# Attention scores and maxima written in two column groups of 64, with TensorE's middle rows as a loop and a reordered front

**Profile.** One profiled execution on the slowest core, in us unless ns is written; L12 is line 12 of the kernel. 1 busy time (PEld: TensorE's weight loads), 2 busy tenths in 40 slices (PEclk: granted clock), 3 DMA queues, 4 the chain that ended last, 5 costly groups with the idle time before them and its releaser, 6 DMA issues.

```text
span 1217.9 us, 15337 instructions
## 1 busy us (share of the span) xinstructions
PE 1159.4 (95%) x5916; PEld 489.8 (40%) x5916; DVE 818.7 (67%) x1173; ACT 682.7 (56%) x1257; POOL 193.8 (16%) x144
## 2 busy tenths in 40 slices
PE   5999779999999999999999999999999999999998
PEld 5753336666666522232233322223322223422323
DVE  6479723333343788888877888887788888688812
ACT  4665331111111377776765767766576776567785
POOL 2525643444432200010000001000001000000000
PEclk9999989999999999999999999999999999999999
DMA  6744694777331103223031350330404213011001
GB/s 223 196 136 146 204 269 109 161 161 156 105 100 18 18 1 53 36 53 53 9 45 23 66 88 1 52 53 2 87 2 87 41 13 54 1 36 36 1 2 35
DMA packets 69032, 89.25 MB, mean 73 GB/s; under 512 B 9760, under 2 KB 52256, under 8 KB 68832
## 3 DMA queue, kind: packets, MB, share of 16 engines
q1 hardware_dynamic: 61584, 75.37, 28.1%
q0 software_dynamic: 7376, 12.92, 4.8%
HBM read 58.34 MB, written 29.52 MB: 72 GB/s over the span
## 4 chain that ended last, share of the span: by engine, by line
PE 82%; DVE 11%; ACT 2%; issue 1%; DMA 1%; POOL 1%; SPq 1%; ACTq 0%; DVEq 0%; POOLq 0%
PE PS L1447 19%; PE PS L1338 18%; PE PS L1486 17%; PE PS L1408 9%; PE PS L1424 8%; DVE marks L1003 5%; PE PS L1224 2%; PE PS L1379 2%; ACT expP L777 2%; PE PS L1344 1%; PE PS L1396 1%; DVE arena L853 1%; DVE arena L982 1%; DMA qkbuf<-qk 1%; PE PS L1206 1%
## 5 line engine op out<-in xcount | busy, mean ns | idle before, releaser
L1003 DVE TENSOR_REDUCE marks<-PS 128x1 f32<-128x1024 f32 x512 | 605.0, 1219 | 193.5 <-PE PS L1338 102.6
L777 ACT ACTIVATE expP<-PS 128x512 f32<-128x512 f32 x1024 | 531.6, 602 | 257.7 <-PE PS L1486 255.6
L1447 PE MATMUL PS<-expP,Vg 128*17 128x512 f32 x2048 | 269.5, 598 | 1.0 <-ACT expP L777 0.6
L1338 PE MATMUL PS<-arena 96*128 96x512 bf16 x512 | 153.7, 381 | 6.2 <-DVE marks L1003 6.2
L1486 PE MATMUL PS<-qkbuf 99*128 99x512 bf16 x512 | 157.3, 381 | 1.0 <-ACT expP L777 1.0
L1486 PE MATMUL PS<-arena 99*128 99x512 bf16 x512 | 155.2, 381 | 2.2 <-ACT expP L777 2.2
L750 ACT ACTIVATE arena<-PS,arena 128x512 f32<-128x512 f32 x64 | 44.0, 687 | 191.1 <-PE PS L1408 191.1
L1338 PE MATMUL PS<-qkbuf 96*128 96x512 bf16 x448 | 134.5, 381 | 7.8 <-DVE marks L1003 5.7
L1408 PE MATMUL PS<-arena,expP 128*128 128x512 f32 x256 | 121.8, 598 | 0.0
L1424 PE MATMUL PS<-expP,arena 128*128 128x256 f32 x512 | 114.2, 379 | 0.0
L537 POOL COPY Vg<-V 128x544 f32<-128x544 f32 x16 | 10.7, 712 | 643.9 <-PE PS L1447 643.9
(11 more groups left out here) (183 smaller groups left out, 798.0 us busy)
## 6 DMA issues: line engine op xcount, KB each, us to landing
expP<-fc SPq DMA_DIRECT2D x16, 1024.0 KB
qkbuf<-qk SPq DMA_DIRECT2D x96, 128.0 KB, 5.6
arena<-qk SPq DMA_DIRECT2D x96, 128.0 KB, 5.8
qk<-arena SPq DMA_DIRECT2D x16, 384.0 KB, 3.6
qk<-arena SPq DMA_DIRECT2D x16, 336.0 KB, 2.9
qkbuf<-x SPq DMA_DIRECT2D x8, 512.0 KB, 8.8
table<-qkbuf POOLq DMA_DIRECT2D x8, 512.0 KB, 7.5
acc<-expP SPq DMA_DIRECT2D x8, 512.0 KB, 3.0
```

Source lines behind the costliest of these rows:

```text
L777: nc.scalar.activation(expP[:, p % RING * PAIRS_KT + i // G4, i % G4, :], PS[:, score_bank(g, tile, last), :], ACT.Exp, scale=SCALE).then_ ...
L1003: return nc.vector.tensor_reduce(nmax[:, which, n], PS[:, bank:bank + 2, :].rearrange("p b k -> p (b k)"), AX.X, ALU.max, negate=True)
L1338: ins = mm(PS[:, bank + half, :], q[:, j, qt * P:(qt + 1) * P], k[:, j, half * 512:(half + 1) * 512], start=True, stop=True)
L1447: ins = mm(PS[LO * j:LO * j + VW, PVB, :], Vg[:, g % 2, kt, j, :], expP[:, p % RING * PAIRS_KT + i // G4, j, :], start=kt == 0, stop=kt == ...
```

**Old kernel.**

| | before |
|---|---|
| time, median of 3 runs (lowest to highest) | 1219.45 us (1219.16 to 1223.66) |
| the profiled execution: time, span of the profile | 1219.8 us, 1217.9 us |
| PE, DVE, ACT, POOL busy over the span | 1159.4, 818.7, 682.7, 193.8 us |
| PE, DVE, ACT busy in 200 us of attention (600 to 800) | 195.56, 161.22, 135.29 us |
| PE's granted clock: whole span; 150 to 200 us | 0.994; 0.90 |
| products for maxima in attention | 512 + 448 matmuls, mean 381 ns |
| score tiles | 1,024 matmuls, mean 381 ns |
| value products | 2,048 matmuls (two for each float32 product), mean 598 ns |

**Reference program.**

```python
# attention branch; _rope turns the channels with tables of cos and sin
ct_q = x @ Wd_q_w + Wd_q_b
query = heads(ct_q @ Wu_q_w + Wu_q_b) + heads(_rope(ct_q @ Wq_r_w + Wq_r_b, cos, sin))
ct_kv = x @ Wd_kv_w + Wd_kv_b
key = heads(ct_kv @ Wu_k_w + Wu_k_b) + heads(_rope(x @ Wk_r_w + Wk_r_b, cos, sin))
value = heads(ct_kv @ Wu_v_w + Wu_v_b)
attn = jnp.einsum('bhqd,bhkd->bhqk', query, key) / scale
attn = jax.nn.softmax(attn, axis=-1)
out = jnp.einsum('bhqk,bhkd->bhqd', attn, value)
out = out.transpose(0, 2, 1, 3).reshape(b, s, d_model) @ Wo_w + Wo_b

# expert branch
scores = (jnp.tanh(xf @ gate_w.T) + 1.0) * 0.5
vals, idx = jax.lax.top_k(scores.T, 512)
y = _layernorm(xf[flat_idx].reshape(512, 8, 256), ln_gamma, ln_beta)
h = jax.nn.gelu(jnp.einsum('knd,nfd->knf', y, fc1s) + b1s, approximate=True)
o = (jnp.einsum('knf,ndf->knd', h, fc2s) + b2s) * vals.T[:, :, None]
out = xf.at[flat_idx].add(o.reshape(4096, 256))

# whole
xn = _layernorm(x, axis=-1)
x = x + attention(xn) + experts(xn)
```

**Change tried.**

- In attention each score tile and each product for the maxima is made by two matmuls of 64 stationary columns each, into partitions 0 to 63 and 64 to 127 of the same bank (`in_groups`), with the same moving operand. The experts' own maxima (`first_max` and the uses with `n is None`) keep one matmul of 128 columns. The values stay in four groups of 32.
- TensorE's program for sequences 1 and 2 is a hardware loop instead of unrolled code.
- The front: the raw weights are loaded and folded first; the factor that multiplies the one-hot table (`tiles`) is a bf16 table that GpSimd fills; the step that combines two parts of the index on VectorE is now done by accumulating two matmuls; the load of the first expert's weights waits for the gathered rows of expert 0 and not for the index table; the second gather is issued earlier; the maxima of expert 0 stand in its second layer rather than its first; the rows of the next expert are turned one slice later.

```diff
     parts = [np.eye(P), same, same & (i[:, None] < i[None, :]), np.tile(np.arange(LO), (P, 1)), i[:, None],
-             i[:, None] % (E // 2) == np.arange(E // 2)[None, :], i[:, None] // (E // 2) == np.arange(LO)[None, :]]
+             i[:, None] % (E // 2) == np.arange(E // 2)[None, :], i[:, None] // (E // 2) == np.arange(LO)[None, :],
+             P * (i[:, None] // (E // 2) == np.arange(LO)[None, :])]
     tables = [np.concatenate([np.tile(t[:, j % 2 * CH:(j % 2 + 1) * CH], (2, 1)) for j in range(4)]) for t in rope_tables()]
...
         Vg = sb("Vg", [P, 2, KT, G4, VW])
+        tiles = Vg[:, :, :, :, :].rearrange("p a k h d -> p (a k h d)")[:, 0:NT * HI * E // 4].bitcast(BF16).rearrange("p (t n) -> p t n", t=NT)
         marks = sb("marks", [P, RUN])
...
+            sp.dma_start(raw[:, 0:8 * D + 5 * P], folds).then_inc(s["raw_in"], 16)
+            sp.dma_start(col[:, :], cols).then_inc(s["raw_in"], 16)
             load_x(0)
             sp.dma_start(consts[:, 0:FIXED], const[:, 0:FIXED]).then_inc(s["const_in"], 16)
-            load_x(1)
-            load_x(2)
-            sp.dma_start(raw[:, 0:8 * D + 5 * P], folds).then_inc(s["raw_in"], 16)
-            sp.dma_start(col[:, :], cols).then_inc(s["raw_in"], 16)
-            load_x(3)
+            for c in range(1, 4):
+                load_x(c)
             sp.dma_start(w_gate[:, :, :], gate.rearrange("(k p) e -> p k e", p=P)).then_inc(s["gate_in"], 16)
...
                 store_parts(k)
-            sp.wait_ge(s["tok_ready"], 1)
+            store_parts(10)
+            sp.wait_ge(s["got_in0"], 64)
             load_expert(0, 0)
-            for k in range(10, 12):
-                store_parts(k)
+            store_parts(11)
             store_h0(0)
...
                 nc.gpsimd.dma_start(table[:, D:ROW].rearrange("(t p) e -> p t e", p=P), wtok[:, :, :]).then_inc(s["wcol_out"], 16)
-            for k in range(11):
+            nc.gpsimd.tensor_copy(tiles[:, :, :], ramp[:, 0:NT].unsqueeze(2).broadcast_to([P, NT, HI * E // 2])).then_inc(s["tiles_done"], 1)
+            for k in range(8):
+                third_parts(k)
+            pool.wait_ge(s["hi_done_oh"], 2)
+            for k in range(8, 11):
                 third_parts(k)
...
             head_low(0)
+            gather(1)
             third_parts(13)
...
             third_parts(15)
-            gather(1)
             for e in range(E):
...
             normalise_high(0)
+            act.wait_ge(s["folded"], 3)
+            nc.scalar.activation(w_q[:, :, :].rearrange("p k d -> p (k d)"), PS[:, 4, :], ACT.Copy).then_inc(s["w_done"], 1)
+            nc.scalar.activation(w_v[:, :, :].rearrange("p k d -> p (k d)"), PS[:, 6, :], ACT.Copy).then_inc(s["w_done"], 1)
             normalise_high(1)
...
             normalise_high(3)
-            act.wait_ge(s["folded"], 3)
-            nc.scalar.activation(w_q[:, :, :].rearrange("p k d -> p (k d)"), PS[:, 4, :], ACT.Copy).then_inc(s["w_done"], 1)
-            nc.scalar.activation(w_v[:, :, :].rearrange("p k d -> p (k d)"), PS[:, 6, :], ACT.Copy).then_inc(s["w_done"], 1)
             copy_xnT(2)
...
+            sum_weights()
             statistics(0)
...
             normalise_low(1)
-            sum_weights()
+            fold_weights()
             statistics(3)
...
             normalise_low(3)
-            fold_weights()
             statistics(5)
...
             remainders(8)
+            remainders(9)
             for c in range(2):
...
             last.then_inc(s["oh_done"], 1)
-            remainders(9)
             dve.wait_ge(s["oh_done"], 1)
+            dve.wait_ge(s["tiles_done"], 1)
             for half in range(2):
                 nc.vector.tensor_tensor(out=oh_hi[:, half, :, 1, :, :].rearrange("p t l e -> p t (l e)"), in0=oh[:, half, :, :, :].rearrange("p t l e -> p t (l e)"),
-                                        in1=ramp[:, 0:NT].unsqueeze(2).broadcast_to([P, NT, HI * E // 2]), op=ALU.mult).then_inc(s["hi_done_oh"], 1)
+                                        in1=tiles[:, :, :], op=ALU.mult).then_inc(s["hi_done_oh"], 1)
             remainders(10)
+            dve.wait_ge(s["tok_ready"], 1)
+            nc.vector.tensor_tensor(out=tok, in0=PS[:, 2, 0:E * 2 * HI].rearrange("p (h w e) -> p h w e", h=2, e=E // 2),
+                                    in1=own_expert.unsqueeze(1).unsqueeze(1).broadcast_to([P, 2, 2 * HI, E // 2]), op=ALU.mult).then_inc(s["tok_done"], 1)
             remainders(11)
-            dve.wait_ge(s["tok_ready"], 1)
-            chain(nc.vector.tensor_tensor(out=tok, in0=PS[:, 2, 0:E * 2 * HI].rearrange("p (h w e) -> p h w e", h=2, e=E // 2),
-                                          in1=own_expert.unsqueeze(1).unsqueeze(1).broadcast_to([P, 2, 2 * HI, E // 2]), op=ALU.mult))
-            nc.vector.scalar_tensor_tensor(out=token, in0=tok[:, :, HI:2 * HI, :], scalar=float(P), in1=tok[:, :, 0:HI, :],
-                                           op0=ALU.mult, op1=ALU.add).then_inc(s["tok_done"], 1)
             dve.wait_ge(s["idx_ready"], 1)
...
                 chain.start(2 * e + done)
+                if e == 0:
+                    norm_rows(1, 0, 1)
                 for i in range(PER_EXPERT):
+                    if e == 0 and i == 2:
+                        yT_out(1)
                     dve.wait_ge(s["side_ready"], e * PER_EXPERT + i + 1)
                     max_into(0, bass.ds(e * PER_EXPERT + i, 1), 6).then_inc(s["side_done"], 1)
-                if more:
+                if e > 0 and more:
                     norm_rows(e + 1, h + cc, 1 - cc)
                     yT_out(e + 1)
-                else:
+                if not more:
                     run_side(lead_uses, MAXES, lead_bank, NG - 1, None)
...
+            fold()
+            pe.wait_ge(s["const_in"], 16)
             turn_xn(0)
             turn_xn(1)
-            fold()
+            value_tile(0)
             turn_xn(2)
             turn_xn(3)
-            value_tile(0)
             turn_xn(4)
...
                 for half in range(2):
-                    last = mm(PS[LO * q:LO * (q + 1), 2, half * 16:half * 16 + 16], fold_experts,
-                              token[:, half, 4 * q:4 * q + 4, :].rearrange("p l e -> p (l e)"), start=True, stop=True)
+                    for w, weights in enumerate((fold_experts, fold_tiles)):
+                        last = mm(PS[LO * q:LO * (q + 1), 2, half * 16:half * 16 + 16], weights,
+                                  tok[:, half, w * HI + 4 * q:w * HI + 4 * q + 4, :].rearrange("p l e -> p (l e)"), start=w == 0, stop=w == 1)
             last.then_inc(s["idx_ready"], 1)
...
+            def in_groups(bank, rows, at, moving):
+
+                for q in range(2):
+                    part = slice(64 * q, 64 * (q + 1))
+                    ins = mm(PS[part, bank, :], rows[:, at + part.start:at + part.stop], moving, start=True, stop=True)
+                return ins
+
             def side_use(u, count, bank, g, n, done):
...
                     for half in range(2):
-                        ins = mm(PS[:, bank + half, :], q[:, j, qt * P:(qt + 1) * P], k[:, j, half * 512:(half + 1) * 512], start=True, stop=True)
+                        moving = k[:, j, half * 512:(half + 1) * 512]
+                        if n is None:
+                            ins = mm(PS[:, bank + half, :], q[:, j, qt * P:(qt + 1) * P], moving, start=True, stop=True)
+                        else:
+                            ins = in_groups(bank + half, q[:, j, :], qt * P, moving)
                 elif u[0] == "neg":
...
                     last.then_inc(s["hT_ready"], 1)
-                    first_max(h, cc, f // 2, f % 2)
+                    if e > 0:
+                        first_max(h, cc, f // 2, f % 2)
                 if not more:
...
                 for sl in range(4):
-                    if more and sl == 1:
+                    if more and sl == 2:
                         turn_rows(e + 1, h + cc, 1 - cc)
...
                             pe.wait_ge(s["hT_done"], e * 8 + f + 1)
-
-                        k, at_place = divmod(sl * (FF // P) + f - 1, 3)
+                        i, at_place = divmod(sl * (FF // P) + f - 9, 5)
+                        if e == 0 and at_place == 0 and 0 <= i < PER_EXPERT:
+                            for half in range(2):
+                                first_max(h, cc, i, half)
+
+                        k, at_place = divmod(sl * (FF // P) + f - 4, 3)
                         if not more and at_place == 0 and 0 <= k < len(lead_uses):
...
                                 pe.wait_ge(s["exp_done"], number - 2)
-                            mm(PS[:, score_bank(g, tile, last), :], qkb[g][0:AUG, 1, j, kt * P:(kt + 1) * P],
-                               qkb[g][0:AUG, 0, j, half * 512:(half + 1) * 512], start=True, stop=True).then_inc(s["sc_ready"], 1)
+                            in_groups(score_bank(g, tile, last), qkb[g][0:AUG, 1, j, :], kt * P,
```

(13 more changed lines are left out.)

**Predicted.** TensorE was taken to bound attention, working 195 of 200 us. From 1219.5 us, minus 14 for the front, plus 4 for issues and loop, came 1209.5, drawn to 1207 by possibly cheaper width switches; range 1168 to 1232 us.

**Effect.** About level: a run takes 0.24% less time than it did.

The changed kernel takes 1218.95 us (median of 20 runs, 1215.39 to 1222.66), the kernel before 1222.79 us beside it (20 runs, 1218.88 to 1224.82). The ratio is 0.9976, 95% interval 0.9964 to 0.9987: faster by a quarter of a per cent. The profiled execution of before (1219.8 us) is one of its short ones and that of after (1222.15 us, span 1220.1 us) one of its long ones, so the two spans stand the other way round than the medians. Stages are compared by the traces all the same: an ordinary group of heads repeats in them to hundredths of a microsecond.

A forecast was written before the change was run, and what follows sets the result against it.

The forecast's parts named there:

- The gain in the front: Before attention: 14 us less, 8 on the path of VectorE's steps and the turning wait, 6 for q and k.
- its 0.22 us: Attention, split scores and maxima: two groups stream the same 512 columns at once, each tile keeps 0.22 us, nothing saved.
- its 0.2 us: Attention, changing group width to 32 and back: about 0.2 us, 256 times, 50 us in all, taken to stay.
- The chance that the forecast left for 64 to 32 being cheaper than 128 to 32: Attention's width changes: cheaper switching could save up to 50 us; it drew the likeliest time from 1209.5 to 1207 us.
- The extra issues and the loop's counters: TensorE in attention: the added instruction issues and the loop's counters cost perhaps 4 us.
- the path over the indices to the first turned rows: Front: VectorE's steps and TensorE's wait before turning expert 0's rows are one path, not two sums; 8 us gained.
- TensorE's wait for q and k: Front: the 6.17 us wait before the first maximum is filled as maxima move behind the first layer; 6 us gained.
- The two products on VectorE: Front: the two products of 7.04 us become all-bf16 and may lose 3 us.
- and not 5: Front: the indices come about 5 us earlier, so TensorE's 3.69 us wait before turning expert 0's rows largely goes.
- only exchanges one wait for another: Front: the reordered start was said only to exchange one wait for another; no gain or loss was counted.

**Why the forecast of a clear gain was wrong.**

The forecast was 1207 us, a per cent faster, with 0.68 on faster by over half a per cent; measured was a quarter of a per cent. The gain in the front came in the size forecast; what failed is the term for what attention would cost: about 4 us for the extra issues and the loop, where it cost 15.7 us by the traces and 14.3 us by medians.

The main cause of the measured outcome: the front gives some 15 to 18 us, and both changes in attention take most of it back. With the new front alone the kernel took 1204.68 us against 1222.77 of the kernel before; with two column groups of 64 added, 1215.52; with the loop as well, 1218.95 (timed apart, beside a kernel before of 1222.79). So the two groups cost 10.8 us and the loop about 3.4 us more. Step by step:

1. **Each tile keeps its 0.22 us, since two groups stream the same columns at once.** Right. Two tiles follow each other in 0.43 to 0.44 us as one matmul each, as two and as four.

2. **The change of group width stays, from 64 to 32, with its 0.2 us for every four score tiles.** Right, and shown. The step to the value products (which use column groups of 32) and the step behind them take 0.53 and 0.99 us at full width and 0.55 and 0.98 us in groups of 64; only when the tiles too were cut into groups of 32 did they fall to 0.45 and 0.87 us. That kernel, loop included, took 1171.2 us. The chance that the forecast left for 64 to 32 being cheaper than 128 to 32, and by which it moved its likeliest time down from 1209.5, found nothing. The Trainium skill says in TensorEngine Tiling (Array Packing), Tiling Modes, that changing the tiling mode, as against the tile alone, drains TensorE; the three kernels agree, with about 0.2 us for the two changes in a period of 2.8 us.

3. **The extra issues and the loop's counters cost perhaps 4 us.** This is the step that failed, in both halves. The issues and the counters themselves cost nothing that shows; two other things did.
   - *The groups of 64.* An ordinary group of heads grew from 48.39 to 49.02 us, and fell back to 48.40 when the full width alone was restored. Over 16 groups that is about 10 us, with somewhat more where a sequence is finished, near the 10.8 us measured. It arises at the changes and not between tiles: the time from one set of value products to the next is mostly 0.03 us longer (2.88 to 2.91), 256 times, some 8 us. Beside that there are changes that did not exist before. The transposes are full width, as the tiles were; from the first of four transpose matmuls in a row to the next tile it is 0.50 us ahead of a full-width tile and 0.59 ahead of one in groups of 64, and such a stretch, of which an ordinary group has two, grew from 3.42 to 3.50 us. The forecast counted the changes that stayed and not those that came. Weight loads of 64 columns take 109 to 110 ns in the profile where those of 128 take 97, and those of 32 take 95. The Trainium skill, same page, Restrictions and Gotchas, says that column tiling can't be had with fast weight load, which fits the longer loads of the 64, though those of 32, column tiles as well, are not longer; whether the loads cause the longer period wasn't separated.
   - *The loop.* Its counters and its waits on registers cost nothing: inside the loop groups are as short as outside (48.93 against 49.02 us). What costs is the single jump back. TensorE stands still for 2.5 us, and then is granted 0.50 of its clock, 1.2 GHz, for about 6 us; the group takes 53.70 us in place of 49. With the rows unrolled it takes 49.02. I had looked for a cost spread over the loop, where it is one stop.

4. **The front gives 14 us: 8 on the path over the indices to the first turned rows, 6 from TensorE's wait for q and k.** The size was right (13.5 us to the same point in the two traces, 15.3 with the front alone), but the parts were not, so a good part of the agreement is luck.
   - *The indices.* The two products on VectorE fell from 7.04 to 2.34 us, more than forecast. Yet the indices came 2.0 us earlier (133.41 to 131.45) and not 5, because the scores reach the search for the thresholds 2.3 us later (46.14 to 48.40). With the weights loaded first, VectorE's first statistics of x begin later (4.79 to 9.13 us), and TensorE's granted clock over the first 46 us fell from 0.96 to 0.85. The delay goes with the clock: of two more kernels with the same front, one had the statistics at 8.26 us, a clock of 0.85 and the scores at 47.70; the other had them at 8.19 us, but a clock of 0.93, the scores at 45.56 and the indices at 128.59. So "only exchanges one wait for another" left out the clock; what lowers it there wasn't tested.
   - *The turned rows.* They came 3.3 us earlier (151.27 to 147.95), with the wait before them down from 3.69 to 2.27 us only. The first expert's first layer then began only 1.5 us earlier (157.31 to 155.77), behind a new stop of 1.60 us. The trace has a chain for it: a store of q and k parts now stands in the queue behind the load of the first weights; issued at 142.12 us, it landed at 149.82 and 151.42, where the same two transfers, issued at 141.65, had taken 3.1 and 3.6 us in the kernel before. ScalarE waited 9.58 us for it, VectorE 4.93 us for ScalarE, and only then could VectorE write out the turned rows (154.15 us). So the reordering of the loads took part of its gain back, and the 8 us became 1.5.
   - *q and k.* The wait of 6.17 us is gone, as forecast; a new one of 1.28 us for ScalarE stands nearby. Behind the old wait the granted clock had been 0.56 (165.3 to 169.1 us), and four matmuls took 3.31 us instead of 1.88; these 1.4 us came back too.
   - *What the forecast left out.* TensorE had waited four times, 4.1 us in all, for VectorE to normalise the next expert's rows; with the rows turned one slice later all four waits are gone, and so is one of 1.0 us for the maxima.

   Together these are 12.9 us, as much as the experts' last activation on ScalarE came earlier (397.01 to 384.13 us).

**What to carry to other kernels.**

Where TensorE alternated here between matmuls of two widths, the price was at the changes and not in the widths: the full-width products could be cut into as many column groups as their neighbour has, at the same pace for each tile, and then the change was free; two groups left it. Half of the way is not half of the gain. Count also the changes that the new width brings, here at the transposes. A saving of this kind is found by comparing starts in the timeline with what the same matmuls take in a long run of their own kind. Where a hardware loop replaces a few unrolled rows, look for the one stop at the jump, and for the clock behind it.

**What the runs showed of the hardware that was not expected.**

- Four column groups of bf16 matmuls with 512 moving columns, all reading the same moving data, ran a tile here in the time of one full-width matmul (0.43 to 0.44 us for two tiles), with loads and matmuls together at 80 instructions in 2.62 us.
- The jump back in TensorE's loop stopped it for 2.1, 2.5 and 4.1 us in the kernels with full width, groups of 64 and groups of 32, in the order of the number of instructions in the loop. In all three the stop fell on a transfer of q and k that had just been issued (twelve loads from 801.19 on in the changed kernel), but that alone doesn't stop TensorE: with the rows unrolled the same loads begin at 800.71 without a stop. The traces also show that instructions are brought in at the jump: the DMA queue for instructions starts a transfer of 16 KB at 801.49 us in the changed kernel (TensorE stops at 802.1) and at 794.64 at full width, and two, at 773.95 and 774.34, in groups of 32; the unrolled kernel has none between 788.4 and 807.0. That the stop is a wait for these instructions fits, but wasn't tested.
- Behind a stop of 2.5 us the granted clock was 0.50 for about 6 us, with TensorE busy all the time, so the jump cost 4.7 us and not 2.5.
